# Second attention, its norm and the third attention's queries run batch by batch, in part between gathered expert rows

## The diff under test

The work is cut by batch. While the rows of batch b are gathered and added, VectorE's list now holds the norm, the copy of the turned x, and the splits for queries and keys of batch b-1, and the state mask of batch b-2. TensorE and ScalarE have matching lists. After the last row come the last batch and, interleaved with it, the reading of the states; the output projection, the norm and the queries follow batch by batch. The copy of the turned x of the first norm goes from ScalarE to VectorE, and both bias additions go from VectorE to GpSimd. A query part is cast by ScalarE directly into its first slot of `q_st`, a batch at a time; VectorE copies only the slots that repeat it (three of six). Four of the key turns move behind the queries. Semaphores `groups_known` and `tok_known` become counts of `route_vec`, and later counts are shifted.

```diff
@@ -283,13 +300,13 @@
         loop_mem.close()
 
         lqT = sb("lqT", [P, KD, TOK])
-        lq_low = sb("lq_low", [P, 2, 512])
+        lq_low = sb("lq_low", [P, 4, 512])
         lk = sb("lk", [P, TILES, D])
-        lk_low = sb("lk_low", [P, 2, D])
         lv = sb("lv", [P, TILES, D])
         kv = sb("kv", [P, B * KD, KVW])
         l_den = sb("l_den", [P, TILES, KD, LB])
         l_out = sb("l_out", [P, TILES, D])
+        lk_low = l_out
         mem.pop()
...
+            def project_kv(t):
+                pe.wait_ge(xT_copied, 4 * TURN["x2"] + t // 2 + 1)
+                if t >= 2:
+                    pe.wait_ge(lkv_added, 3 * (t - 2) + 2)
+                for k in range(KD):
+                    last = mm(bank(1 + t % 2), xT[:, k, t * P:(t + 1) * P], l_wkv[:, k, :], start=(k == 0), stop=(k == KD - 1))
                 last.then_inc(lproj_ready, 1)
-            for t in range(TILES):
-                if t >= 4:
-                    pe.wait_ge(lkv_added, 2 * (t - 3))
-                for k in range(KD):
-                    last = mm(bank(t % 4), xT[:, k, t * P:(t + 1) * P], l_wkv[:, k, :], start=(k == 0), stop=(k == KD - 1))
-                last.then_inc(lproj_ready, 1)
-
-            pe.wait_ge(elu_split, 8)
-            for n in range(B * KD):
-                b, m = n // KD, n % KD
-                pe.wait_ge(elu_done, 4 + 2 * b + 2)
-                if n >= 4:
-                    pe.wait_ge(kv_masked, n - 3)
-                c = slice(m * P, (m + 1) * P)
-                for t in range(2):
-                    mm(ps[:, 4 + n % 4, 0:P], lk[:, 2 * b + t, c], lv[:, 2 * b + t, c], start=(t == 0), stop=(t == 1))
-                for t in range(2):
-                    last = mm(ps[:, 4 + n % 4, P:KVW], lk[:, 2 * b + t, c], ones[:, 0:LB], start=(t == 0), stop=(t == 1))
+
+            def keys_values(b):
+
+                pe.wait_ge(k_done, 2 * b + 2)
+                if b:
+                    pe.wait_ge(kv_masked, LINEAR_VEC["kv", b - 1])
+                for m in range(KD):
+                    c, o = slice(m * P, (m + 1) * P), 256 * m
+                    for t in range(2):
+                        mm(ps[:, 3, o:o + P], lk[:, 2 * b + t, c], lv[:, 2 * b + t, c], start=(t == 0), stop=(t == 1))
+                    for t in range(2):
+                        last = mm(ps[:, 3, o + P:o + KVW], lk[:, 2 * b + t, c], ones[:, 0:LB], start=(t == 0), stop=(t == 1))
                 last.then_inc(kv_ready, 1)
-            pe.wait_ge(elu_done, 4)
-            for t in range(TILES):
+
+            def read_state(t):
+
...
+                elif t > 4:
+                    pe.wait_ge(kv_masked, LINEAR_VEC["read", t - 3])
                 for m in range(KD):
-                    last = mm(ps[:, t % 4, m * KVW:(m + 1) * KVW], lqT[:, m, t * P:(t + 1) * P], kv[:, KD * b + m, :],
+                    last = mm(ps[:, READ_BANK[t], m * KVW:(m + 1) * KVW], lqT[:, m, t * P:(t + 1) * P], kv[:, KD * b + m, :],
                               start=True, stop=True)
                 last.then_inc(kv_ready, 1)
 
-            def turn_att(src):
-
-                for b in range(B):
...
+                    for t in range(2):
+                        last = nc.tensor.transpose(ps[:, bk, k * 256 + t * P:k * 256 + (t + 1) * P],
+                                                   src[:, 2 * b + t, k * P:(k + 1) * P], ident[:])
+                last.then_inc(x_turned, 1)
+
+            def turn_read(b):
+
+                pe.wait_ge(kv_masked, LINEAR_VEC["read", 2 * b + 1])
+                if b < 2:
+                    pe.wait_ge(elu_split, 16)
+                else:
+                    pe.wait_ge(xT_copied, 4 * TURN["att0"] + b - 1)
+                turn_batch(l_out, b, 5 + 2 * (b % 2))
+
+            def mix_read(b):
+                pe.wait_ge(xT_copied, 4 * TURN["att0"] + b + 1)
+                for t in (2 * b, 2 * b + 1):
+                    if t >= 3:
+                        pe.wait_ge(attended, t - 2)
                     for k in range(KD):
-                        for t in range(2):
-                            last = nc.tensor.transpose(ps[:, 4 + b, k * 256 + t * P:k * 256 + (t + 1) * P],
-                                                       src[:, 2 * b + t, k * P:(k + 1) * P], ident[:])
-                    last.then_inc(x_turned, 1)
+                        last = mm(ps[:, 1 + t % 3, 0:D], xT[:, k, t * P:(t + 1) * P], l_wo[:, k, :], start=(k == 0),
+                                  stop=(k == KD - 1))
+                    last.then_inc(proj_out_ready, 1)
+
+            def turn_mixed(b):
+
+                pe.wait_ge(normed, 24 + 2 * b + 2)
+                if b < 2:
+                    pe.wait_ge(kv_masked, LINEAR_VEC["read", (7, 5)[b]])
+                else:
+                    pe.wait_ge(xT_copied, 4 * TURN["x3"] + b - 1)
+                turn_batch(xres, b, 4 * (b % 2))
+
+            def project_query(b):
+                pe.wait_ge(xT_copied, 4 * TURN["x3"] + b + 1)
+                if b == 3:
+                    pe.wait_ge(rotated, 2 * TILES + 2)
+                for t in range(2):
+                    for k in range(KD):
+                        c = (2 * b + t) * P
+                        last = mm(ps[:, QUERY_BANK[b], t * 256:(t + 1) * 256], xT[:, k, c:c + P], x_wq[:, k, :], start=(k == 0),
...
+            pe.wait_ge(layer_loaded, 240)
+            for b in range(B):
+                if b == 3:
+                    read_state(0)
+                    read_state(1)
+                turn_added(b)
+                project_kv(2 * b)
+                project_kv(2 * b + 1)
+                project_q(b)
+                if b < 3:
+                    keys_values(b)
+            read_state(2)
+            read_state(3)
+            keys_values(3)
+            turn_read(0)
+            read_state(4)
+            read_state(5)
+            mix_read(0)
+            turn_read(1)
+            read_state(6)
+            read_state(7)
+            mix_read(1)
+            turn_read(2)
+            mix_read(2)
+            turn_read(3)
+            turn_mixed(0)
+            mix_read(3)
+            project_query(0)
+            for b in range(1, B):
+                turn_mixed(b)
+                project_query(b)
+            pe.wait_ge(attended, TILES)
+            pe.wait_ge(xT_copied, 4 * TURN["x3"] + 3)
             for n in range(EARLY_KEYS, XPAIRS):
-                turn_key(n, 4 + n - EARLY_KEYS)
-
-            turn_x(3)
-            copy_x_wait(3)
-            for b in range(B):
-                pe.wait_ge(ksT_copied, EARLY_KEYS // 2 + b + 1)
-                for t in range(2):
-                    for k in range(KD):
-                        c = (2 * b + t) * P
...
-            pe.wait_ge(stacked, 12)
-            pe.wait_ge(pool_set, 13)
+                turn_key(n, (n + 1) % 4)
+
...
+            pe.wait_ge(stacked, 14)
+            pe.wait_ge(pool_set, 14)
             pe.wait_ge(turns_done, 48)
...
+            def add_bias(bias):
+                for b in range(B):
+                    r = xres[:, 2 * b:2 * b + 2, :]
+                    G.tensor_tensor(r, r, bias[:].unsqueeze(1).to_broadcast([P, 2, D]), ALU.add).then_inc(bias_added, 1)
+
+            pool.wait_ge(x_turned, 4 * TURN["x2"] + 4)
+            pool.wait_ge(elu_done, 8)
+            add_bias(l_bo)
+            G.memset(q_st[:, 0:6, :, SHIFT:SLOT], 0.0).then_inc(pool_set, 1)
+            pool.wait_ge(bias_added, B)
+            pool.wait_ge(attended, TILES)
             G.memset(v_cols[:], 0.0).then_inc(pool_set, 1)
-            pool.wait_ge(pool_set, 11)
+            G.memset(q_st[:, 6:8, :, SHIFT:SLOT], 0.0).then_inc(pool_set, 1)
+            pool.wait_ge(pool_set, 12)
             for s in range(2):
                 den = QUAD // 2 + XD_H * s
                 G.memset(v_cols[:, s, :, :, den:den + XD_H], 1.0).then_inc(pool_set, 1)
+            pool.wait_ge(x_turned, 4 * TURN["x3"] + 4)
+            pool.wait_ge(stacked, 14)
+            add_bias(x_bo)
             pool.wait_ge(xv_copied, TILES)
-            pool.wait_ge(pool_set, 13)
+            pool.wait_ge(pool_set, 14)
 
             def place_v(g, st):
 
...
+                    act.wait_ge(elu_split, 4 * b + 2 * m + 2)
+                    f(lq_low[:, n, c], lq_low[:, n, c], ACT.Exp).then_inc(elu_exp, 1)
+
+            def exp_k(t):
+                act.wait_ge(lkv_added, 3 * t + 3)
+                f(lk_low[:, t, :], lk_low[:, t, :], ACT.Exp).then_inc(k_exp, 1)
+
+            def copy_turned(n, b, bk):
...
+            def copy_read(b):
+                copy_turned("att0", b, 5 + 2 * (b % 2))
+
+            def copy_mixed(b):
+                copy_turned("x3", b, 4 * (b % 2))
+
+            def scale_mixed(b):
...
+                    act.wait_ge(part_rest, QREST[b, j - 1])
+                else:
+                    act.wait_ge(rotated, 2 * TILES + 2 * (b + 1))
+                    act.wait_ge(proj_out_ready, TILES)
+                first = Q_PARTS.index(j) * XD_H
```

(240 more changed lines are left out.)

188 lines of the change are left out of this document (74 added, 114 removed).

## The computation

```python
def layernorm(x): return (x - mean(x)) / sqrt(var(x) + 1e-5)      # over the 256 channels
...
# layer 0, experts: each token takes 6 of 64 experts, and one shared
x = layernorm(x + sum over 6 picks of weight * expert_row + shared)
# layer 1, second attention: linear, 16 heads of 16 channels
Q = elu(x @ wq.T + bq) + 1;  K = elu(x @ wk.T + bk) + 1;  V = x @ wv.T + bv
KV = einsum("bhsd,bhse->bhde", K, V);  K_sum = sum(K, axis=-2)
out = einsum("bhsd,bhde->bhse", Q, KV) / (einsum("bhsd,bhd->bhs", Q, K_sum) + 1e-8)
x = layernorm(x + out @ wo.T + bo)
# layer 1, third attention: 32 heads of 8 channels, over the context
q = rope(x @ Wq, pos);  k = rope(ctx @ Wk, pos)
x = layernorm(x + softmax(q @ k.T / sqrt(8)) @ v @ Wout + bout)
...
```

## Where the time went without the edit

| what | before |
|---|---|
| time, median of 3 runs | 1069.47 us |
| time of the profiled execution | 1069.32 us |
| its span in the trace | 1067.2 us |
| TensorE matmuls busy | 882.4 us (83%) |
| VectorE busy | 788.1 us (74%) |
| ScalarE busy | 491.3 us (46%) |
| GpSimd busy | 399.6 us (37%) |

### One profiled run, no edit

One profiled execution on the slowest core, in us unless ns is written; L12 is line 12 of the kernel. 1 busy time (PEld: TensorE's weight loads), 2 busy tenths in 40 slices (PEclk: granted clock), 3 DMA queues, 4 the chain that ended last, 5 costly groups with the idle time before them and its releaser, 6 DMA issues.

```text
span 1067.2 us, 15906 instructions
## 1 busy us (share of the span) xinstructions
PE 882.4 (83%) x5211; PEld 569.7 (53%) x5211; DVE 788.1 (74%) x1416; ACT 491.3 (46%) x921; POOL 399.6 (37%) x281
## 2 busy tenths in 40 slices
PE   7789999999999999957789998996009856887776
PEld 2456666666666666635667776674004743333443
DVE  6669797979797979797835556655448789987987
ACT  3544444444444444434343333454002245877575
POOL 2244646565656565662033433324760020000013
PEclk9789999999999999988889999999559968899988
DMA  5811111111111111106239998995330011000001
GB/s 175 276 47 64 59 64 59 64 59 64 59 64 59 64 59 49 50 1 171 88 108 306 316 319 261 294 275 119 104 99 1 1 38 46 5 6 5 1 6 35
DMA packets 53813, 105.05 MB, mean 98 GB/s; under 512 B 8481, under 2 KB 26281, under 8 KB 53257
## 3 DMA queue, kind: packets, MB, share of 16 engines
q1 hardware_dynamic: 48009, 88.76, 25.3%
q0 software_dynamic: 5760, 15.74, 5.8%
HBM read 87.34 MB, written 17.14 MB: 98 GB/s over the span
## 4 chain that ended last, share of the span: by engine, by line
PE 42%; DVE 31%; issue 8%; POOL 7%; ACT 5%; DMA 5%; SPq 2%; DVEq 0%; POOLq 0%; ACTq 0%
PE ps L685 5%; DVE row_max L2228 4%; POOL key_part L1338 4%; PE ps L861 4%; PE ps L770 4%; PE ps L650 4%; PE ps L873 3%; DMA y_dram<-y_out 3%; PE ps L640 2%; DVE state L1775 2%; PE ps L1117 2%; DVE stats L1780 2%; PE ps L698 2%; DVE on L1848 2%; DVE ss L1841 1%
## 5 line engine op out<-in xcount | busy, mean ns | idle before, releaser
L1259 POOL TENSOR_TENSOR state<-state,c_row 128x1024 f32<-128x1024 f32 x32 | 77.3, 2415 | 182.3 <-DVE state L1775 99.7
L685 PE MATMUL ps<-w_vg,xT 128*128 128x512 f32 x256 | 120.0, 613 | 7.0 <-DVE th L1799 7.0
L1310 POOL DMA_INDIRECT xg<-x_dram,tok_of x68 | 65.1, 958 | 146.8 <-PE ps L919 100.5
L861 PE MATMUL ps<-w_gv,xgT 128*128 128x352 f32 (+1 forms) x272 | 90.5, 478 | 0.4 <-issue 0.4
L1252 POOL TENSOR_TENSOR drive<-du,b_row 128x1024 f32<-128x1024 f32 x32 | 90.3, 2822 | 0.2
L1786 DVE TENSOR_TENSOR aT<-ps,tri 128x768 f32<-128x768 f32 x64 | 60.0, 956 | 34.9 <-PE ps L650 34.5
L640 PE MATMUL ps<-xT,w_qks 128*128 128x512 f32 x192 | 84.9, 593 | 0.0
L1775 DVE TENSOR_TENSOR_SCAN state<-decay,drive 128x1024 f32<-128x1024 f32 x32 | 84.0, 2626 | 0.0
L1372 ACT ACTIVATE probT<-ps 128x512 f32<-128x512 f32 x128 | 69.5, 595 | 30.0 <-PE ps L1103 29.3
L2228 DVE TENSOR_REDUCE row_max<-ps 128x4 f32<-128x1024 f32 x64 | 74.3, 1218 | 8.3 <-PE ps L1082 7.5
L685 PEld LDWEIGHTS ps<-w_vg,xT 128*128 128x128 f32 x256 | 47.8, 197 | 56.8 <-issue 46.5
(11 more groups left out here) (299 smaller groups left out, 2014.1 us busy)
## 6 DMA issues: line engine op xcount, KB each, us to landing
w_gv<-in_w_gv SPq DMA_DIRECT2D x68, 352.0 KB
w_dn<-in_w_dn SPq DMA_DIRECT2D x68, 176.0 KB
y_dram<-y_out SPq DMA_DIRECT2D x68, 128.0 KB, 6.7
b_row<-x_dbl_dram SPq DMA_DIRECT2D x16, 512.0 KB, 3.7
c_row<-x_dbl_dram SPq DMA_DIRECT2D x16, 512.0 KB, 4.8
y_dram<-blank SPq DMA_DIRECT2D x4, 1408.0 KB, 13.4
w_vg<-in_wvg SPq DMA_DIRECT2D x8, 512.0 KB, 3.3
w_qks<-in_wqks SPq DMA_DIRECT2D x8, 384.0 KB, 2.9
```

The lines of the kernel that those rows point to most:

```text
L685: last = mm(bank(PJ + t % 2), xT[:, k, t * P:(t + 1) * P], w_vg[:, k, :], start=(k == 0), stop=(k == KD - 1))
L861: last = mm(ps[:, j, 0:2 * F], x_of(k), w(k), start=(k == 0), stop=(k == KD - 1))
L1259: G.tensor_tensor(state[:, n % 2], state[:, n % 2], c_row[:, j], ALU.mult).then_inc(read_out, 1)
```

## Timing with the edit

Faster: a run takes 2.5% less time than it did.

The changed kernel takes 1042.03 us (median of four, 1040.82 to 1048.58) against 1070.5 us before on the same occasion; the ratio is 0.9745, with a 95% interval of 0.9707 to 0.9783. The profiled execution took 1041.95 us with a span of 1040.1 us.

What follows compares the result with a forecast made beforehand. GpSimd's gathers, then a 77.8 us tail laid out at VectorE's rate, were taken to bound the kernel; 1069.5 us, less 22 for a tail of 56, plus 5 for a later last row, gave 1052.5 us, range 1041 to 1063.

Steps and rivals of the forecast that it cites:

- The stage that bounds: Gathers: GpSimd sets the pace, TensorE idle, VectorE busy 9.58 of 20 us; then 77.8 us in which nothing is gathered.
- The work that moves: First norm, projections, splits: three quarters go ahead of the last row, 12 us of VectorE's work, about 10 of projections.
- The starting amount: Tail, last landing to first turn of the queries: 77.8 us hold about 62 us of VectorE's work.
- Waits: Tail: waits of one batch for another, some for TensorE, estimated at 11 us beside 45 us of VectorE's work.
- The biases: Tail: GpSimd takes the bias additions, 5 us off VectorE's work.
- The delay of the last row: Gathers: TensorE's projections at clock 0.50 may hold VectorE's list and the row additions; last row 5 us later.
- The rival of the low clock: Clock stays 0.50 through gathers and tail: TensorE's 35 us take 70, last row 12 later, 1074 us; slower 0.04.

## Afterwards

### Why the time fell by 28 us where 17 were forecast

The main cause of the gain is that three of the four batches of the second attention's norm, projections, splits and states run while GpSimd issues the gathers, on VectorE and TensorE alike. With all rows added first and the order otherwise fitted to that, the kernel takes 1064.55 us instead of 1042.03: 22.5 us of the 28.5 are the interleaving. The other 4.5 to 6 us (1069.09 or 1070.5 less 1064.55) are everything else: the later stages batch by batch, the parts cast into slots, the biases on GpSimd.

Two stretches are used below. The gathers run from GpSimd's first gather to the end of the last row addition, 62.2 us before the change and 65.7 after; the tail runs from there to the first turn of the queries, 77.2 us before and 48.2 after.

Point by point:

- **The stage that bounds.** The forecast said that GpSimd paces the gathers with TensorE idle and VectorE half free, and that 77.8 us of attention follow them. Both held, and the place of the gain was right.
- **The work that moves: the step that failed.** The sum took 12 us of VectorE's work ahead of the last row, and of TensorE's only 10 us of key and value projections. It left a tail of 45 us of VectorE's work and 11 us of waits, 56 us. Measured were 41.6 us of work and 48.2 - 41.6 = 6.6 us without, 48.2 us together. VectorE did 16.9 us more in the gathers than before (47.20 against 30.31). The 12 us had been read from a window that ends at 820 us, but the splits of keys and values ran until 828.7 us and the masking of the states until 834.2. TensorE's busy time in the tail fell by 22.2 us (57.62 to 35.44), because not only key and value projections but also query projections, turns and states of three batches left it. The forecast had that size, 35 us of TensorE's work in the tail, in its case for a slower kernel, and did not use it in its sum. With the three batches put back behind the rows, in the order fitted to that, there were 18.7 us of VectorE and 21.0 us of TensorE more in the tail, and it was 23.9 us longer. In that order VectorE waited 6.1 us for key and value projections while TensorE went through them without a pause, so TensorE's share bounds there. The forecast laid the tail out at VectorE's rate and counted TensorE's only as waits: it took too little work out of the tail and left too many waits in it.
- **The starting amount.** The forecast began with 62 us of VectorE's work in the tail, at the rate of its three windows; that rate gives 60.4 us (46.59 of 60, times 77.8), and the trace has 63.35. This error is small beside the others.
- **Waits.** Before, VectorE was idle for 77.24 - 63.35 = 13.9 us of the tail; 11 were forecast to stay and 6.6 did. The order by batch alone did not do that: with all rows first in the fitted order it was idle for 72.12 - 60.29 = 11.8 us. Most of the waits went with the work of the three batches.
- **The biases.** 5 us off VectorE was the forecast, and they were 5.5 us of its work. With both back on it the tail grew by 6.3 us, 1.7 of them slower projections at a low clock that another run shows without this edit; the median rose by 3.6 us, which the spread of four executions covers. The term is right in size as VectorE's work; what it is worth in time is known to a few microseconds only.
- **The delay of the last row.** 5 us were forecast, 3.5 measured. Half was foreseen in kind: TensorE's projections at the low clock hold VectorE's list and the additions behind it. With TensorE kept busy in its pauses by products that nobody reads, that half (1.7 us) vanished, and the kernel took 1039.52 us. The other half (1.8 us) was not foreseen: the 48 gathers took GpSimd 47.37 us instead of 45.58.
- **The rival of the low clock.** The strongest way to a slower kernel was a clock of 0.50 throughout. In the gathers 0.69 was granted and in the tail 0.90. But its mechanism is real and large where TensorE pauses in every batch: with the rows first in the plain order the kernel takes 1077.99 us at 0.83 in the tail, 0.8% more than before the change, and unread products in the pauses bring 9.2 us back. The order fitted to the rows-first case, which has few pauses, gets 0.93.

The measured time lies at the lower edge of the range of 1041 to 1063 us, 1.0 us inside it. Two terms missed the same way: the tail came out 7.8 us shorter than forecast and the delay 1.5 us smaller. The direction and the mechanism were right, and the delay in kind; the size of what left the tail was not.

What stays open: how the 22.5 us divide between VectorE's and TensorE's moved work, since every run moved both together, how the remaining 4.5 to 6 us divide, and whether a better order with all rows first would leave less than 22.5 us to the interleaving. The four key turns that moved behind the queries and the copies of the turned x that went to VectorE were not put back alone.

### What to carry to other kernels

A stage that one engine paces with transfers is room for the next stage, by batches, for all engines at once: count what every engine takes out of the stretch behind it, not only the busiest. Here the largest such amount, 21.0 us of TensorE, came closest to the 23.9 us by which the tail changed; that it does so elsewhere is not shown. Move such work only to where something else fills the waits; the same per-batch order without the rows between took 1077.99 us, 0.8% more than the kernel without batches. An order fitted to that case took 1064.55 us. Where TensorE must pause briefly and often, check its granted clock in narrow windows. Giving it the next batch's projections before the present batch's state was part of the fitted order, with its projections at 3.6 to 3.7 us after the first pair; between the gathered rows that order was not tried.

### What the runs showed of the hardware

**TensorE's clock follows each batch.** In the gathers of the changed kernel, windows of 4 us:

```profile
772.00:776.00 4.00, 2.27 (x10) 1.78 (x9) 2.56 (x7) 0.00 (x0) 3.08 (x4) 0.50 0.42 114
776.00:780.00 4.00, 4.00 (x6) 1.52 (x5) 2.96 (x8) 0.00 (x0) 3.09 (x4) 0.58 0.38 114
780.00:784.00 4.00, 2.83 (x11) 1.71 (x9) 3.61 (x11) 1.25 (x3) 2.90 (x4) 1.00 0.37 107
784.00:788.00 4.00, 2.36 (x14) 2.36 (x14) 3.93 (x12) 0.92 (x3) 3.14 (x3) 0.77 0.35 98
788.00:792.00 4.00, 2.99 (x11) 1.98 (x11) 3.08 (x8) 0.00 (x0) 2.98 (x3) 0.50 0.34 98
```

It is at 0.50 (1.2 GHz) for the turn and most of the key and value projections, at 1.00 (2.4 GHz) for the query projections, and back at 0.50 after the wait of 2.8 us for the keys. The rise comes when the dear part is over: 5.60 and 6.44 us for projections that take 3.60 to 3.70 at full speed. The same instructions can also meet either level from one execution to the next: the last pair of key and value projections took 3.70 us in the profile of the changed kernel, and 5.42 in that of a kernel that differs from it only behind this pair, in how the query parts are cast and copied. The Trainium skill, page "TensorE: Matmul & The Clock Gate", section "Part 1: The HAM clock gate", puts it as "the default state is throttled, and activity releases the throttle"; by that, the trace agrees, with 0.50 after idling and 1.00 once the projections have run.

**Gathers take longer beside the batch's work.** An indirect gather took GpSimd 0.95 us beside the row additions alone; of the 48 before the change only one was longer, 1.16 us, beside two row additions back to back. In the changed kernel three in a row were longer, while VectorE ended the splits and finished the keys and queries of batch 0 (until 771.16 us). GpSimd's timeline, then VectorE's:

```profile
765.54 0.94 POOL L1427 DMA_INDIRECT key_part<-y_dram,slot_idx  x1 [0.31 <-issue]
766.79 1.21 POOL L1427 DMA_INDIRECT key_part<-y_dram,slot_idx  x1 [0.30 <-issue]
768.30 1.55 POOL L1427 DMA_INDIRECT key_part<-y_dram,slot_idx  x1 [0.30 <-issue]
770.15 1.16 POOL L1427 DMA_INDIRECT key_part<-y_dram,slot_idx  x1 [0.30 <-issue]
771.61 0.94 POOL L1427 DMA_INDIRECT key_part<-y_dram,slot_idx  x1 [0.30 <-issue]
...
768.28 0.75 DVE L2310 SCALAR_TENSOR_TENSOR lk<-lk,l_out 128x256 f32<-128x256 f32 x2
768.95 0.47 DVE L2317 SCALAR_TENSOR_TENSOR xres<-key_part,pick_w,xres 128x256 f32<-128x256 f32 x1
769.45 0.43 DVE L1920 BATCH_NORM_STATS2 stats<-xres 128x6 f32<-128x256 f32 x1
...
770.41 0.75 DVE L2297 TENSOR_TENSOR lqT<-lqT,lq_low 128x256 f32<-128x256 f32 x2
...
772.10 0.89 DVE L2272 TENSOR_SCALAR xres<-xres,moments,ln_rstd 128x256 f32<-128x256 f32 x2
```

The lengthening comes with VectorE's denser work, and over the 48 gathers GpSimd was busy 1.8 us longer; the runs show that the two go together, and not which instruction causes it. The Trainium skill, page "SBUF — State Buffer", section "SBUF: two separate sides", says that VectorE in a two-port mode, which an fp32 copy within SBUF is enough for, locks GpSimd out of the port over which it writes the descriptors of its own DMAs. Beside the gather of 1.55 us the trace has no such copy, only combinations of two operands and a statistic (the first three of VectorE's rows above), so that this lock is the cause here is not shown. The two instructions of the norm at 772.10 us, with one operand from a tile each, ran beside a gather of 0.94 us.
